# Router logits and the table of expert weights turned by VectorE instead of TensorE in a fused attention and mixture-of-experts block

**Profiler page.** One profiled execution on the slowest core, in us unless ns is written; L12 is line 12 of the kernel. 1 busy time (PEld: TensorE's weight loads), 2 busy tenths in 40 slices (PEclk: granted clock), 3 DMA queues, 4 the chain that ended last, 5 costly groups with the idle time before them and its releaser, 6 DMA issues.

```text
span 168.5 us, 3024 instructions
## 1 busy us (share of the span) xinstructions
PE 163.0 (97%) x834; PEld 131.7 (78%) x834; DVE 141.4 (84%) x394; ACT 132.7 (79%) x247; POOL 48.1 (29%) x59
## 2 busy tenths in 40 slices
PE   7899999999999999999999999999999999999992
PEld 5756588989999878888888876888888888888860
DVE  1869875967997999997799999899999898989842
ACT  3337877899699889998598689889878889888842
POOL 3344246856998030000491000192000000000000
PEclk9999999999999999999999999999999999999998
DMA  6990000000000690000590010086010067010001
GB/s 161 361 425 12 4 0 0 2 4 0 0 0 6 188 305 11 0 0 10 192 288 20 4 58 0 11 256 239 2 64 0 10 250 245 0 64 4 0 0 62
DMA packets 7040, 13.72 MB, mean 81 GB/s; under 512 B 952, under 2 KB 1872, under 8 KB 6768
## 3 DMA queue, kind: packets, MB, share of 16 engines
q1 hardware_dynamic: 6880, 13.34, 22.9%
q10 hardware_dynamic: 144, 0.20, 0.6%
HBM read 12.42 MB, written 1.11 MB: 80 GB/s over the span
## 4 chain that ended last, share of the span: by engine, by line
PE 77%; DVE 12%; issue 3%; ACT 2%; POOL 2%; DMA 2%; DVEq 0%; ACTq 0%
PE bank L971 20%; PE bank L973 20%; PE bank L972 20%; PE bank L1065 4%; PE bank L1027 3%; PE bank L1039 2%; DVE stats L621 2%; DVE nmax L675 2%; DMA x_sb<-x 2%; DVE x_sb L688 1%; PE bank L1004 1%; PE bank L988 1%; DVE t_lo L915 1%; PE bank L1051 1%; DVE bank L732 1%
## 5 line engine op out<-in xcount | busy, mean ns | idle before, releaser
L575 ACT ACTIVATE p_sb<-bank,late_sb 128x512 f32<-128x512 f32 x72 | 49.3, 684 | 6.3 <-PE bank L973 5.5
L587 ACT ACTIVATE t_hi<-pt_sb 128x512 fp32r<-128x512 f32 x64 | 40.3, 630 | 6.8 <-DVE pt_sb L907 6.1
L915 DVE TENSOR_TENSOR t_lo<-pt_sb,t_hi 128x512 fp32r<-128x512 f32 x64 | 43.8, 684 | 1.5 <-ACT t_hi L587 1.3
L971 PE MATMUL bank<-t_hi,w_hi 128*128 128x512 f32 x72 | 29.4, 409 | 0.2 <-DVE t_lo L915 0.2
L971 PE MATMUL bank<-h_hi,w_hi 128*128 128x512 f32 x72 | 28.9, 402 | 0.0
L973 PE MATMUL bank<-h_hi,w_lo 128*128 128x512 f32 x72 | 28.5, 396 | 0.0
L972 PE MATMUL bank<-t_lo,w_hi 128*128 128x512 f32 x72 | 28.5, 396 | 0.0
L973 PE MATMUL bank<-t_hi,w_lo 128*128 128x512 f32 x72 | 28.5, 396 | 0.0
L972 PE MATMUL bank<-h_lo,w_hi 128*128 128x512 f32 x72 | 28.5, 396 | 0.0
L406 POOL TENSOR_TENSOR ex<-euler,le 128x32 f32<-128x32 f32 x2 | 12.8, 6420 | 39.7 <-DVE le L721 39.7
L907 DVE TENSOR_TENSOR pt_sb<-p_sb,wb_even 128x512 f32<-128x512 f32 x32 | 21.9, 684 | 1.7 <-ACT p_sb L575 1.7
(11 more groups left out here) (132 smaller groups left out, 247.7 us busy)
## 6 DMA issues: line engine op xcount, KB each, us to landing
wb_even<-wt_dram SPq DMA_DIRECT2D x16, 256.0 KB, 5.3
w_sb<-wt_dram SPq DMA_DIRECT2D x16, 256.0 KB, 5.0
w_sb<-w SPq DMA_DIRECT2D x2, 1152.0 KB, 8.0
x_sb<-x SPq DMA_DIRECT2D x3, 256.0 KB, 4.5
out<-x_sb SPq DMA_DIRECT2D x3, 256.0 KB, 2.0
x_sb<-x SPq DMA_DIRECT2D x2, 128.0 KB, 3.0
out<-x_sb SPq DMA_DIRECT2D x2, 128.0 KB, 1.8
late_sb<-late SPq DMA_DIRECT2D x1, 205.5 KB, 3.1
```

The costliest lines, as they stand in the source:

```text
L575: act.activation(act_sb[:, K % SL], hid_ps[K % AHEAD][:], ACT.Gelu, bias=b1[:, k // HC, k % HC:k % HC + 1]).then_inc(gelu_ready, 1)
L587: act.activation(t_hi[:, K % SL], src[:, K % SL], ACT.Copy).then_inc(t_hi_ready, 1)
L915: dve.tensor_tensor(t_lo[:, K % SL], src[:, K % SL], full(t_hi[:, K % SL]), ALU.subtract).then_inc(t_lo_ready, 1)
L971: pe.matmul(ps, lhs[0], rhs[0], start=start, stop=False)
```

**Starting point.**

- median of 3 runs: 170.41 us (170.29 to 170.67)
- profiled execution: own time: 170.46 us
- profiled execution: span: 168.5 us
- granted TensorE clock, mean: 0.997
- TensorE busy: 163.0 us, 97%
- VectorE busy: 141.4 us, 84%
- ScalarE busy: 132.7 us, 79%
- chain that ended last: TensorE 77%, VectorE 12%, issue 3%

**Computes.**

```python
h = _layernorm(x) * (1 + ca) + sa
x = x + ga * attention(h, Wq, Wk, Wv)
h = _layernorm(x) * (1 + cb) + sb
flat = h.reshape(T, d)
probs = softmax(flat @ router_w + router_b)
topk_probs, topk_idx = top_k(probs, 2)
weights = zeros_like(probs).at[arange(T)[:, None], topk_idx].add(topk_probs)
shared = gelu(flat @ sw1 + sb1) @ sw2 + sb2
h1 = gelu(einsum('td,edh->teh', flat, rw1) + rb1)
expert_out = einsum('teh,ehd->ted', h1, rw2) + rb2
x = x + gb * (shared + einsum('ted,te->td', expert_out, weights))
```

**Modification.** The router's weights, padded from 8 to 32 columns, become the stationary operand and the tokens the moving one. The logits of each 128 tokens land in a 32-partition tile of one bank, and VectorE turns them in 32x32 blocks. The weight table is kept as three tables (whole, high, low) of 32 columns for each 128 tokens; VectorE turns all three in one operation. The whole table goes to DRAM and comes back broadcast as before; the high and low tables go to DRAM too and come back as the rows of `wt_t`, which is set to zero once at the start. The bias product of a batch is moved from its fourth to its ninth step. In the last half batch of attention both row maxima now come before the last third of batch 0's routing, and the middle third moves from the end of half batch 6 to behind the first row maximum of half batch 7.

```diff
-    WHOLE = 96
+    G = 32
+    WHOLE, HI, LO = range(3)
...
-    ROUTE_ATTENTION = (6, 6, 6)
+    ROUTE_ATTENTION = (6, 6, 7)
...
-    WT_AT = (12, 12, 11)
+    BIAS_AT = 8
...
+        logits_ps = q_ps[:, 0:T * G].rearrange("p (t g) -> p t g", t=T)
...
+            def load_split(b):
+                for kind in (HI, LO):
+                    sp.dma_start(wt_dram[b, kind].rearrange("g (t n) -> t g n", t=T), wst_t[:, kind]).then_inc(wt_split_stored, 16)
+                sp.wait_ge(wt_t_zeroed, 1)
+                sp.wait_ge(wt_split_stored, 32 * (b + 1))
+                if b >= 2:
+                    sp.wait_ge(accumulated, (b - 1) * NK)
+                for q, kind in ((0, HI), (32, LO), (64, HI)):
+                    sp.dma_start(full(wt_t[q:q + E, b % 2]), wt_dram[b, kind, 0:E]).then_inc(wt_t_in[b % 2], 16)
...
             def spread_weights(b):
 
-                sp.wait_ge(wt_rows_ready, b + 1)
-                sp.dma_start(wt_dram[b], wt_rows[WHOLE:WHOLE + E, b % 2]).then_inc(wt_stored, 16)
+                sp.wait_ge(wst_turned, b + 1)
+                sp.dma_start(wt_dram[b, WHOLE].rearrange("g (t n) -> t g n", t=T), wst_t[:, WHOLE]).then_inc(wt_stored, 16)
+                if b:
+                    load_split(b)
                 sp.wait_ge(wt_stored, 16 * (b + 1))
...
+                if b == 0 and e == NE - 1:
+                    load_split(b)
...
+            pool.memset(full(wt_t[:]), 0.0).then_inc(wt_t_zeroed, 1)
...
-                act.activation(wt_rows[WHOLE:, b % 2], a_ps[WHOLE:WHOLE + E, :], ACT.Copy).then_inc(wt_rows_ready, 1)
...
-                dve.tensor_tensor(lg[:, b], q_ps[:, b * T * E:(b + 1) * T * E].rearrange("p (t e) -> p t e", t=T),
-                                  rb_sb[:, None, :].to_broadcast([P, T, E]), ALU.add).then_inc(logits_ready, 1)
+                dve.transpose(lgt[:].rearrange("p t g -> p (t g)"), q_ps[:, 0:T * G]).then_inc(logits_turned, 1)
+                dve.wait_ge(logits_turned, b + 1)
+                dve.tensor_tensor(lg[:, b], lgt[:, :, 0:E], rb_sb[:, None, :].to_broadcast([P, T, E]), ALU.add).then_inc(logits_ready, 1)
...
-                step(dve.tensor_copy, wst[:, :, 0:E].bitcast(F32R), wt)
+                step(dve.tensor_copy, wst[:, HI, :, 0:E].bitcast(F32R), wt)
                 yield
-                dve.tensor_copy(wst[:, :, 64:64 + E].bitcast(F32R), wt)
-                step(dve.tensor_copy, wst[:, :, WHOLE:WHOLE + E], wt)
+                step(dve.tensor_copy, wst[:, WHOLE, :, 0:E], wt)
...
                 yield
-
-            def weights_t(b):
-                dve.wait_ge(wt_rows_ready, b + 1)
-                if b >= 2:
-                    dve.wait_ge(accumulated, (b - 1) * NK)
-                dve.tensor_copy(wt_t[:, b % 2], a_ps[0:KW, :]).then_inc(wt_t_ready, 1)
+                dve.wait_ge(route_steps_done, count[0])
+                dve.wait_ge(wst_ready, b + 1)
+                if b:
+                    dve.wait_ge(wt_stored, 16 * b)
+                    dve.wait_ge(wt_split_stored, 32 * b)
+                dve.transpose(wst_t[:].rearrange("p k n -> p (k n)"), wst[:].rearrange("p k t g -> p (k t g)")).then_inc(wst_turned, 1)
+                yield
...
                     if u == U - 1:
-                        route_on(ROUTE_ATTENTION[2])
+                        route_on(ROUTE_ATTENTION[1])
...
-                if u == U - 2:
-                    route_on(ROUTE_ATTENTION[1])
+                if u == U - 1:
+                    route_on(ROUTE_ATTENTION[2])
...
-            weights_t(0)
...
-                    i = pe.matmul(q_ps[:, (b * T + t) * E:(b * T + t + 1) * E], h2[:, b % 2, t * P:(t + 1) * P], router_w, start=True, stop=True)
+                    i = pe.matmul(q_ps[t * G:(t + 1) * G, 0:T * G], router_w, h2[:, b % 2, t * P:(t + 1) * P], start=True, stop=True)
...
-            def w_transposes(b):
...
-                for t in range(T):
-                    i = pe.transpose(a_ps[0:WHOLE + E, t * P:(t + 1) * P], wst[:, t], ident[:])
-                i.then_inc(wst_transposed, 1)
...
             def expert_bias(b):
-                pe.wait_ge(wt_t_ready, b + 1)
+                pe.wait_ge(wt_t_in[b % 2], 48 * (b // 2 + 1))
...
-                pe.wait_ge(wt_t_ready, min(b + 2, B))
+                pe.wait_ge(h2_ready, min(b + 3, B))
...
-                if k == 3:
+                if k == BIAS_AT:
                     expert_bias(b)
```

More of the change, by code:

```diff
@@ L80, in adaln_attention_moe @@
         wv = late_sb[:, o:o + D]; o += D
-        router_w = late_sb[:, o:o + E]; o += E
+        router_w = late_sb[:, o:o + G]; o += G
         b1 = late_sb[:, o:o + NK].rearrange("p (e c) -> p e c", c=HC); o += NK
@@ L148, in adaln_attention_moe @@
         chosen_first = sb("chosen_first", [P, T, E])[:]
-        wst = sb("wst", [P, T, WHOLE + E])
-        flat_wst = wst[:].rearrange("p t n -> p (t n)")
+        lgt = sb("lgt", [P, T, G])
+        wst = sb("wst", [P, 3, T, G])
+        flat_wst = wst[:].rearrange("p k t g -> p (k t g)")
+        wst_t = sb("wst_t", [P, 3, P])
         wt_t = sb("wt_t", [KW, 2, S], F32R)
-        wt_rows = sb("wt_rows", [WHOLE + E, 2, S])
         wb_even = sb("wb_even", [P, E, S])
         wb = (wb_even, w_sb[:, 0:E * S].rearrange("p (e s) -> p e s", e=E))
-        wt_dram = nc.dram_tensor("wt_dram", [B, E, S], F32).ap()
+        wt_dram = nc.dram_tensor("wt_dram", [B, 3, G, S], F32).ap()
         h2 = sb("h2", [P, 2, S])
@@ L263, in adaln_attention_moe @@
         wst_ready = sem("wst_ready")
-        wst_transposed = sem("wst_transposed")
-        wt_rows_ready = sem("wt_rows_ready")
-        wt_t_ready = sem("wt_t_ready")
+        logits_turned = sem("logits_turned")
+        wt_t_zeroed = sem("wt_t_zeroed")
+        wst_turned = sem("wst_turned")
+        wt_split_stored = sem("wt_split_stored")
+        wt_t_in = [sem(f"wt_t_in{i}") for i in range(2)]
         hidden_ready = sem("hidden_ready")
@@ L335, in spread_weights @@
                         sp.wait_ge(weighed_ready, (b - 1) * (NK - HC) - (NE - 1 - e) * HC)
-                    sp.dma_start(wb[b % 2][:, e - 1], wt_dram[b, e - 1:e].to_broadcast([P, S])).then_inc(wb_in[e], 16)
+                    sp.dma_start(wb[b % 2][:, e - 1], wt_dram[b, WHOLE, e - 1:e].to_broadcast([P, S])).then_inc(wb_in[e], 16)
+                if b == 0 and e == NE - 1:
+                    load_split(b)
             def store(b):
@@ L527, in router_exp @@
                 act.activation(ex[:, b], le[:, b], ACT.Exp).then_inc(router_exp_ready, 1)
-            def weight_rows(b):
-                act.wait_ge(wst_transposed, b + 1)
-                if b >= 2:
-                    act.wait_ge(wt_stored, 16 * (b - 1))
-                act.activation(wt_rows[WHOLE:, b % 2], a_ps[WHOLE:WHOLE + E, :], ACT.Copy).then_inc(wt_rows_ready, 1)
             attention_columns()
@@ L554, in _ @@
                         h2_make((u - U + 3) // HB)
-                if u == U - 1:
-                    weight_rows(0)
                 if u == U:
@@ L608, in _ @@
                 split_hi(K)
-                if b + 1 < B and k == WT_AT[b] + 2:
-                    weight_rows(b + 1)
                 if b and k == 2:
@@ L764, in router_steps @@
                 if b:
-                    dve.wait_ge(wst_transposed, b)
-                step(dve.tensor_copy, wst[:, :, 0:E].bitcast(F32R), wt)
+                    dve.wait_ge(wst_turned, b)
+                step(dve.tensor_copy, wst[:, HI, :, 0:E].bitcast(F32R), wt)
                 yield
-                dve.tensor_copy(wst[:, :, 64:64 + E].bitcast(F32R), wt)
-                step(dve.tensor_copy, wst[:, :, WHOLE:WHOLE + E], wt)
+                step(dve.tensor_copy, wst[:, WHOLE, :, 0:E], wt)
                 assert count[0] == ROUTE_STEPS * (b + 1)
-                dve.tensor_tensor(wst[:, :, 32:32 + E].bitcast(F32R), wt, wst[:, :, 0:E], ALU.subtract).then_inc(wst_ready, 1)
+                dve.tensor_tensor(wst[:, LO, :, 0:E].bitcast(F32R), wt, wst[:, HI, :, 0:E], ALU.subtract).then_inc(wst_ready, 1)
                 yield
-            def weights_t(b):
-                dve.wait_ge(wt_rows_ready, b + 1)
-                if b >= 2:
-                    dve.wait_ge(accumulated, (b - 1) * NK)
-                dve.tensor_copy(wt_t[:, b % 2], a_ps[0:KW, :]).then_inc(wt_t_ready, 1)
+                dve.wait_ge(route_steps_done, count[0])
[5 more added lines that the diff above has]
+                yield
             stats1_half(0)
@@ L953, in _ @@
                         next(route, None)
-                    if k == WT_AT[b] + 3:
-                        weights_t(b + 1)
                 if NORM2_LAST <= K < NORM2_LAST + T:
@@ L1075, in n2_transposes @@
                     pe.wait_ge(h2_ready, b)
-                if b >= 2:
-                    pe.wait_ge(wt_t_ready, b - 1)
                 if b == B - 1:
@@ L1157, in _ @@
                 if u == U - 1:
-                    w_transposes(0)
                     router(1)
@@ L1228, in _ @@
                     hidden(n)
```

(4 more changed lines are left out.)

**Estimate beforehand.** The prediction took TensorE to bound the kernel where the change takes work from it, and VectorE's order between attention and experts. 170.4 less 1.5 (weight transposes) and 0.2 (that passage) gave 168.7 us, range 167.7 to 170.2.

**Effect.** Change in run time: +0.36%.

| | before | after |
|---|---|---|
| median | 170.38 us (22 runs, 169.77 to 170.77) | 170.81 us (22 runs, 169.91 to 172.40) |
| profiled execution: own time | 170.46 us | 170.49 us |
| profiled execution: span | 168.5 us | 168.6 us |
| TensorE busy | 163.0 us | 159.5 us |
| VectorE busy | 141.4 us | 142.3 us |

The ratio after to before is 1.0036, 95% interval 1.0019 to 1.0052: the kernel became slower by some 0.6 us (0.4 by the medians), and its executions now spread over 2.5 us instead of 1.0. The ratios in this document leave out executions more than 1.5% longer than the same kernel's fastest. The profiled execution is one of the quicker ones: its span is that of the kernel before to 0.1 us, with TensorE busy for 3.5 us less, so all that went out of TensorE's work turned into waiting.

The account below looks back on a forecast made before the run.

Parts of the forecast that it names:

- the reading of the path: From 62 to 160 us TensorE bounds, busy 97.79 of 98 us; between attention and experts VectorE's order sets the pace.
- 1.5 us from the weight transposes of three batches: Among the experts, removing three batches' weight transposes saves 3 x (0.44 + 0.09), 1.3 to 1.6 us; 1.5 in the sum.
- Logits equal at eight passes: Logits on TensorE still need eight passes, moving 128 columns instead of loading 128; counted as equal to the 0.79 us before.
- VectorE even: VectorE loses a 0.67 us eviction and a small copy, gains two transposes of about 0.5 and 0.2 us: even.
- 0.2 us gained in the passage between attention and experts: Earlier last row maximum and weight store, against batch 1's logits waiting for batch 0's table; 0.2 us gained, transposes included.
- the prediction's way to a slower time: Batch 0's longer routing chain holds TensorE up 1 us before batch 1's logits; part of the 170.8 us case.
- The sum without the queue: Whole kernel: 170.4 - 1.5 - 0.2, so 168.7 us.
- Slower by starved products: VectorE transposes starve dense expert products by about 0.3 us in three batches; with the routing hold-up 170.8 us; slower 0.12.

**Why the prediction was wrong.**

- **The measured outcome's main cause.** The kernel is 0.36% slower because the sync queue puts two 64 KB stores, the wait for their landing and three reloads between the store of the weight table and its broadcasts in batches 1 to 3. The first broadcast of batch 3 left 5.53 us behind its store instead of 1.47, and VectorE waited 2.43 us for it. With the split tables (high and low) moved behind the broadcasts, and nothing else, it left 2.43 us behind the store, VectorE did not wait there, and the kernel took 168.72 us, 0.992 of the kernel before. The same move in a kernel with batch 0's routing at its old places took it from 171.09 to 168.95 us on the same chip. The same traffic put into the kernel before made each of four executions longer than its median by 2.5 us or more. The reloads are not needed until the bias product in the ninth step; the broadcasts are needed in batch 3's first.
- **The step that failed** is the reading of the path: the prediction followed TensorE, VectorE and ScalarE, and of the sync queue only the store of batch 0, the one batch where the split tables go last. The extra stores, the wait and the reloads in the diff had no term in the sum. The trace of before would have priced the miss: batch 3's first weighting ran at 137.31 us, 3.47 us after its broadcast was issued at 133.84, when the shortest landing of a broadcast into the same buffer is 3.0 us. The path had at most half a microsecond to spare, and the diff put 4.06 us on it (3.10 by the split tables, 0.96 by the larger store), of which the earlier table gave 2.79 back in these two traces.
- **1.5 us from the weight transposes of three batches: right in kind, somewhat too large.** The prediction took 0.44 us for each group and 0.09 for a slower first product behind it. That slower product (0.33 us) stood behind the logits; behind the transposes the first product took 0.24 us like the others, so the rows of before gave 3 x 0.44, 1.3 us.
- **Logits equal at eight passes: wrong by a size.** They take 0.36 us instead of 0.79. With the 0.10 us more that the next product pays, that is about 0.33 us less for each of the two batches whose logits fall among the experts, 0.7 us that the sum did not have.
- **VectorE even: nearly.** The transposes took 0.57 and 0.31 us, estimated at 0.5 and 0.2; with all of them in place but the split tables behind the broadcasts, TensorE waited for the experts' products only 0.6 us from 60 to 145 us.
- **0.2 us gained in the passage between attention and experts: wrong.** From batch 0's logits to the twelfth accumulation of its experts TensorE took 36.49 us in the changed kernel and 36.19 before, a loss of 0.3, although batch 0's transposes were gone and the logits shorter there. It waited 0.95 us before batch 1's logits, as the prediction's way to a slower time had it. With batch 0's routing back at its old places that wait became 0.35 us and another of 0.97 us came in, and the stretch took 36.74 us: the new order is the better of the two in the traces, by some 0.3 us, but the times with the split tables moved, 168.72 and 168.95 us, don't tell them apart.
- **The sum without the queue: near, partly by luck.** With the split tables moved the profiled span fell by 1.7 us (168.5 to 166.8), the time by 1.2 us by the medians and 0.8% by the ratio, near the 1.7 us forecast. The terms above, 1.3 and 0.7 less and 0.3 more, give 1.7 too, but no run takes the transposes and the logits apart: a gain that was not forecast stood in for one that did not come.
- **Slower by starved products: near in its time, wrong in cause.** This way gave 170.8 us, and 170.81 was measured. The products did starve, for want of the broadcast weights and not because VectorE was busy with transposes, and the order that takes most of the stall before batch 1's logits away gained nothing; that the times agree is luck.

**What to carry to other kernels.**

List a queue's commands in order, with their waits, whenever a diff adds transfers to it: a wait in an in-order queue delays everything behind it, however urgent. For each transfer read from the trace how long before its first use it lands, and put those without slack first; here a path with at most 0.5 us of slack decided between 0.8% faster and 0.4% slower. When an engine's busy time falls and the time does not, look where the other engines now wait, and take "issue" ahead of an operation that reads loaded data as a question to the queue that loads it.

**What the runs showed of the hardware.**

Four groups of two fp32 passes with 32 stationary columns each, into four 32-partition tiles of one bank, took 0.36 us for eight passes of 128 columns; four transposes of 128 columns each, over the whole array, took 0.44 us in the kernel before, more than twice as long for a pass. The Trainium skill's "TensorEngine Tiling (Array Packing)", section "Key Properties", says that different tiles can execute their weight loads and matmuls in parallel, and that a change of the tiling mode drains the engine. The 0.36 us for the eight passes, and the 0.43 us for the first product behind them where it took 0.33 behind the untiled logits, are in keeping with both but show neither: a weight load of 32 columns also took 0.11 us here, where one of 128 columns of the untiled logits took 0.19, and no run took the two causes apart.

A 64 KB store from 128 partitions in runs of 512 bytes needed 2.43 us from its issue until the queue went on behind its landing (in the kernel with the split tables moved behind the broadcasts), where 16 KB from 8 partitions needed 1.47 in the kernel before, both in batch 3; its issue alone took 0.53 us instead of 0.29.

In the kernel before with the split tables' stores and reloads added to its queue, the execution of 175.17 us had TensorE standing still for 2.2 us (1.06 and 1.16 us of the first two windows below). Windows of that execution (length, then TensorE, weight loads, VectorE, ScalarE, GpSimd, clock, DMA):

```profile
140.00:142.00 2.00, 0.94 (x5) 0.41 (x3) 0.28 (x1) 0.00 (x0) 0.00 (x0) 1.00 0.93 290
142.00:144.00 2.00, 0.84 (x3) 0.72 (x4) 2.00 (x4) 1.55 (x3) 0.00 (x0) 0.90 0.97 313
144.00:148.00 4.00, 4.00 (x12) 3.15 (x12) 3.86 (x7) 3.47 (x7) 0.00 (x0) 0.62 0.50 191
148.00:152.00 4.00, 4.00 (x18) 3.21 (x18) 3.33 (x7) 3.41 (x6) 0.00 (x0) 1.00 0.00 0
```

The granted clock falls to a mean of 0.62 over 144 to 148 us, and 12 matmuls are done in 4 us instead of 18. In steps of half a microsecond it is 1.00 until 143.5, 0.50 (the lower of its two levels, 1.2 GHz instead of 2.4) from 144 to 147, and 1.00 again from 147.5. So it fell about half a microsecond after TensorE had taken up work again at 143.16 us. At the lower level the products started 0.43 us apart instead of 0.23; the eight steps from 143.77 to 147.12 us cost some 1.5 us more than at the upper one. In the changed kernel's profiled execution TensorE stood still for 1.06 us at the same place, and no such fall followed. These are two traces of two kernels, and what decides between them is not shown. Nor is the cause of the changed kernel's wide spread: its longest executions, 172.40 and 172.19 us, had a mean clock of 0.990 and 0.997, its shortest, 169.91 and 169.94 us, 0.997 and 0.989. With the split tables behind the broadcasts the spread was 0.3 us in four runs.
